# Last expert layer: the weights of the first product stand in the array in parts of 128 and 48 columns, copied per block on VectorE

### What does this kernel compute?

```python
logits = xf @ gate_w.T
topw, topi = jax.lax.top_k(jax.nn.softmax(logits, axis=-1), 2)
topw = topw / (topw.sum(axis=-1, keepdims=True) + 1e-20)
wdense = jnp.zeros((T, 8)).at[jnp.arange(T)[:, None], topi].set(topw)
hg = jnp.einsum('th,ehi->eti', xf, wg)          # h = 128, i = 176
hu = jnp.einsum('th,ehi->eti', xf, wu)
eo = jnp.einsum('eti,eih->eth', jax.nn.silu(hg) * hu, wd)
y = jnp.einsum('te,eth->th', wdense, eo)
shared = jax.nn.silu(xf @ swg) * (xf @ swu) @ swd
return (y + shared).reshape(B, S, H)
```

### What was edited?

For `moe3` the roles in the first product are swapped: the expert's weights are the stationary operand and the block's 128 rows the moving one, so that the hidden values come out with features on partitions. 352 weight columns are split into 128 and 48 for gate and for up, four matmuls of 128 moving columns; the 48 of the gate stand in column positions 64 to 111 and the 48 of up in 0 to 47. The stationary operand is read at a fixed address: VectorE reads the expert's number into a register and copies the block's 128 x 352 weights into one of two buffers (`stage`). Silu and the gate product are each two instructions, over 128 and over 48 partitions. The two transposes and ScalarE's copy of them are gone, and the second product is cut 128 + 48 instead of 88 + 88, with its weights laid out accordingly (seven loads instead of six). The semaphore `b_t2` counts no `moe3` blocks any more, hence `TURNED0`.

```diff
-        m_down, at = carve(at, MC, 2 * E, D)
+        M1 = MI - P
+        M_DOWN0, M_DOWN1 = at, at + E * D
+        m_down0, at = carve(at, P, E, D)
+        m_down1, at = carve(at, P, E, D)
...
+        stage = hb
...
+        b_w = sem("b_w")
...
+        DIRECT = ('moe3',)
+        STAGED0 = {"moe0": 0, "moe3": 0}
+        TURNED0 = {"moe0": 0, "shared": NBLOCKS["moe0"], "moe3": NBLOCKS["moe0"] + TILES}
...
+                    elif kind == "moe3":
+                        pe.wait_ge(b_w, b + STAGED0[kind] + 1)
+                        for rows, at, from_ in ((slice(0, P), 0, 0), (slice(0, P), 2 * P, MI), (slice(64, 64 + M1), P, P), (slice(0, M1), P, MI + P)):
+                            r = mm(psS[rows, q % 2, at:at + P], stage[q % 2][:, from_:from_ + rows.stop - rows.start], xbT[q % 2],
+                                   start=True, stop=True)
                     else:
-                        w = FF if kind == "moe0" else 2 * MI
+                        w = FF
                         r = mm(psS[:, q % 2, 0:w], xbT[q % 2], expert_w[:, ds(expert(q, b) * w, w)], start=True, stop=True)
...
                 def down(q, b):
-                    pe.wait_ge(b_hc, k + 1)
+                    if kind in DIRECT:
+                        pe.wait_ge(b_hd, k + 1)
+                    else:
+                        pe.wait_ge(b_hc, b + TURNED0[kind] + 1)
                     since(k - 1, b_ye, k)
+                    if kind == "moe3":
+                        mm(psC[:, 0:D], hbT[q % 2][:, 0:P], expert_w[:, ds(e * D + M_DOWN0, D)], start=True, stop=False)
+                        mm(psC[:, 0:D], hbT[q % 2][0:M1, P:2 * P], expert_w[0:M1, ds(e * D + M_DOWN1, D)], start=False, stop=True)\
+                            .then_inc(b_m2, 1)
+                        held.pop(q, None)
+                        return
...
-                    if lo >= 0 and (hi is None or s < nb):
+                    if kind not in DIRECT and lo >= 0 and (hi is None or s < nb):
                         h_transpose(q, s)
...
+                    elif kind == "moe3":
+                        since(k - 2, b_hd, k - 1)
+                        act(gated[q % 2][:, 0:P], psS[:, q % 2, 0:P], ACT.Silu)
+                        act(gated[q % 2][0:M1, P:2 * P], psS[64:64 + M1, q % 2, P:2 * P], ACT.Silu).then_inc(b_sg, 1)
...
-                    if lo >= 0 and kind != "moe0" and (hi is None or s < nb):
+                    if lo >= 0 and kind == "shared" and (hi is None or s < nb):
                         h_copy(q, s)
...
+                def weights(q, b):
+                    k = b + b0
+                    e = v.value_load(blk[0:1, 1, ds(b, 1)], min_val=0, max_val=E - 1)
+                    since(k - 2, b_m1, k - 1)
+                    w = FF if kind == "moe0" else 2 * MI
+                    if b < 2:
+                        v.wait_ge(*((tern_ready, 2) if kind == "moe0" else (b_t2, TURNED0["moe3"])))
+                    nc.vector.tensor_copy(stage[q % 2][:, 0:w], expert_w[:, ds(e * w, w)]).then_inc(b_w, 1)
...
                 def gate(q, b):
                     v.wait_ge(b_sg, k + (1 - BLOCK0["shared"]))
+                    if kind == "moe3":
+                        since(k - 2, b_m2, k - 1)
+                        tt(hbT[q % 2][:, 0:P], gated[q % 2][:, 0:P], psS[:, q % 2, 2 * P:3 * P], ALU.mult)
+                        tt(hbT[q % 2][0:M1, P:2 * P], gated[q % 2][0:M1, P:2 * P], psS[0:M1, q % 2, P:2 * P], ALU.mult)\
+                            .then_inc(b_hd, 1)
+                        return
...
                 def step(q, s, lo=-2, hi=None):
                     if kind == "moe0" and lo >= 0 and (hi is None or s < nb):
                         h_copy(q, s)
+                    if kind in DIRECT and (hi is None or s + 2 < nb):
+                        weights((q + 2) % NX, s + 2)
                     if kind != "moe0" and lo >= -1 and (hi is None or s + 1 < nb):
                         gate((q + 1) % NX, s + 1)
```

More of the change, by code:

```diff
@@ L621, in _ @@
                                  (m_gu[:, :, MI:2 * MI], A["L3_ffn_wu"].rearrange("e h i -> h e i")),
-                                 (m_down, A["L3_ffn_wd"].rearrange("e (c p) h -> p (e c) h", p=MC)),
+                                 (m_down0, A["L3_ffn_wd"][:, 0:P].rearrange("e p h -> p e h")),
+                                 (m_down1[0:M1], A["L3_ffn_wd"][:, P:MI].rearrange("e p h -> p e h")),
                                  (s_gu[:, 0, :], A["L3_ffn_swg"]), (s_gu[:, 1, :], A["L3_ffn_swu"]),
@@ L875, in blocks @@
                 m = 0 if kind == "moe0" else 1
-                chunks, kk = {"moe0": (FT, P), "moe3": (2, MC), "shared": (4, MC)}[kind]
+                chunks, kk = {"moe0": (FT, P), "moe3": (2, None), "shared": (4, MC)}[kind]
                 held = {}
@@ L908, in h_transpose @@
                 def h_transpose(q, b):
-                    k = b + b0
-                    pe.wait_ge(b_hd, k + 1)
+                    k = b + TURNED0[kind]
+                    pe.wait_ge(b_hd, b + b0 + 1)
                     since(k - 2, b_hc, k - 1)
@@ L923, in down @@
                             w = s_down[:, f, :]
-                        elif kind == "moe0":
+                        else:
                             w = expert_w[:, ds(e * (FT * D) + (E * FF + f * D), D)]
-                        else:
-                            w = expert_w[0:MC, ds(e * (2 * D) + (E * 2 * MI + f * D), D)]
                         r = mm(psC[:, 0:D], hbT[q % 2][0:kk, f * P:(f + 1) * P], w, start=(f == 0), stop=(f == chunks - 1))
@@ L992, in moe @@
                 if kind == "moe3":
-                    pe.wait_ge(ld_moe3, 16 * 6)
+                    pe.wait_ge(ld_moe3, 16 * 7)
                     blocks("shared")
@@ L1194, in activate @@
                         act(hb[q % 2], psS[:, q % 2, :], ACT.Gelu).then_inc(b_hd, 1)
+                    elif kind == "moe3":
+                        since(k - 2, b_hd, k - 1)
+                        act(gated[q % 2][:, 0:P], psS[:, q % 2, 0:P], ACT.Silu)
+                        act(gated[q % 2][0:M1, P:2 * P], psS[64:64 + M1, q % 2, P:2 * P], ACT.Silu).then_inc(b_sg, 1)
                     else:
-                        n = 4 * MC if kind == "shared" else MI
+                        n = 4 * MC
                         since(k - 2, b_hd, k - 1)
@@ L1201, in h_copy @@
                     k = b + b0
-                    ac.wait_ge(b_t2, k + 1)
+                    ac.wait_ge(b_t2, b + TURNED0[kind] + 1)
                     since(k - 2, b_m2, k - 1)
-                    n = (4 if kind == "shared" else 2) * P
+                    n = 4 * P
                     act(hbT[q % 2][0:MC, 0:n], psH[q % 2][0:MC, 0:n], ACT.Copy).then_inc(b_hc, 1)
@@ L1832, in h_copy @@
                     nc.vector.tensor_copy(hbT[q % 2], psH[q % 2][:, :]).then_inc(b_hc, 1)
+                if kind in DIRECT:
+                    v.wait_ge(r_tab, (0 if kind == "moe0" else 1) + 1)
+                    v.wait_ge(*((ld_moe0, 16 * 9) if kind == "moe0" else (ld_moe3, 16 * 7)))
+                def weights(q, b):
[6 more added lines that the diff above has]
+                    nc.vector.tensor_copy(stage[q % 2][:, 0:w], expert_w[:, ds(e * w, w)]).then_inc(b_w, 1)
                 def gate(q, b):
@@ L1836, in gate @@
                     v.wait_ge(b_sg, k + (1 - BLOCK0["shared"]))
[L1837 to L1840, removed]
+                    if kind == "moe3":
[4 more added lines that the diff above has]
+                        return
+                    kt = b + TURNED0[kind]
+                    since(kt - 2, b_t2, kt - 1)
+                    n = 4 * MC
+                    tt(hb[q % 2][:, 0:n], gated[q % 2][:, 0:n], psT[:, q % 2, 0:n], ALU.mult).then_inc(b_hd, 1)
                 def result(q, b):
```

### What did one profiled run look like?

The page is one execution under the profiler, slowest core; times in us unless marked ns, Lnnn a source line. Parts: engine busy times, 40 slices in busy tenths (PEclk is TensorE's granted clock), DMA queues, the critical chain, the costliest instruction groups (busy, mean ns, idle before and its releaser), DMA issues.

```text
span 674.6 us, 14918 instructions
## 1 busy us (share of the span) xinstructions
PE 536.6 (80%) x5105; PEld 411.1 (61%) x5105; DVE 377.6 (56%) x1120; ACT 294.5 (44%) x621; POOL 355.1 (53%) x373
## 2 busy tenths in 40 slices
PE   3789997764799639878998799588886689999990
PEld 2657786633577525755777666377775668756650
DVE  2828878880244367665777325657767853234443
ACT  2146654121333103226776343577664245455540
POOL 0488855363144442348975224588773377145560
PEclk9859998655799958888999589789989589999995
DMA  7490000039322097000000000448440123122326
GB/s 184 96 251 2 2 2 5 1 58 146 59 56 53 14 236 110 1 1 1 3 2 3 1 0 1 62 64 126 66 64 1 41 75 92 45 54 71 80 55 187
DMA packets 86382, 40.06 MB, mean 59 GB/s; under 512 B 48560, under 2 KB 82543, under 8 KB 86310
## 3 DMA queue, kind: packets, MB, share of 16 engines
q1 hardware_dynamic: 77478, 30.66, 21.9%
q0 software_dynamic: 3584, 6.36, 3.1%
q10 hardware_dynamic: 5248, 2.11, 2.2%
HBM read 28.99 MB, written 10.11 MB: 58 GB/s over the span
## 4 chain that ended last, share of the span: by engine, by line
PE 51%; DVE 12%; POOL 11%; issue 11%; DMA 7%; ACT 6%; SPq 3%; POOLq 0%; DVEq 0%; ACTq 0%
PE psC L928 6%; PE psS L905 5%; PE psT L355 5%; PE psO L725 4%; PE psL L355 4%; POOL work L1297 3%; PE psS L819 3%; PE psS L684 3%; PE psT L835 3%; PE psC L725 3%; DMA work<-dispatched 3%; PE psO L355 3%; ACT pT L1073 3%; PE psS L701 2%; POOL results L1395 2%
## 5 line engine op out<-in xcount | busy, mean ns | idle before, releaser
L1297 POOL TENSOR_TENSOR work<-work,mx 128x1024 f32<-128x1024 f32 x48 | 90.5, 1905 | 43.9 <-DVE mx L1558 43.9
L1395 POOL DMA_INDIRECT results<-work x64 | 62.1, 970 | 94.5 <-DVE work L1849 76.6
L928 PE MATMUL psC<-expert_w,hT 128*128 (+2 forms) x480 | 70.9, 284 | 2.2 <-DVE work L1849 1.7
L1073 ACT ACTIVATE pT<-psT 128x512 f32<-128x512 f32 x96 | 52.9, 595 | 31.4 <-PE psT L355 31.2
L928 PEld LDWEIGHTS psC<-expert_w,hT 88*128 88x128 f32 (+1 forms) x480 | 59.7, 191 | 7.5 <-issue 3.8
L1395 POOL DMA_INDIRECT dispatched<-pay,slot x48 | 48.0, 1000 | 30.2 <-DVE slot L1795 16.5
L355 PE MATMUL psT<-first_tab,work 128*128 128x128 f32 x384 | 56.3, 295 | 8.5 <-ACT work L1066 8.4
L1066 ACT ACTIVATE work<-work 128x1024 f32<-128x1024 f32 x48 | 50.9, 1061 | 17.5 <-POOL work L1297 17.4
L905 PE MATMUL psS<-expert_w,xnF 128*128 x128 | 58.1, 536 | 0.0
L355 PEld LDWEIGHTS psT<-first_tab,work 128*128 128x128 f32 x384 | 47.7, 152 | 15.0 <-ACT work L1066 12.9
L1558 DVE TENSOR_REDUCE mx<-work 128x16 f32<-128x1024 f32 x48 | 56.1, 1209 | 0.2
(11 more groups left out here) (307 smaller groups left out, 1264.2 us busy)
## 6 DMA issues: line engine op xcount, KB each, us to landing
pay<-in_fside_Bx16xSxS SPq DMA_DIRECT2D x32, 256.0 KB, 5.6
work<-dispatched SPq DMA_DIRECT2D x64, 65.0 KB, 1.9
pay<-results SPq DMA_DIRECT2D x12, 256.0 KB, 4.6
expert_w<-in_L_ffn_W SPq DMA_DIRECT2D x1, 2048.0 KB, 8.9
expert_w<-in_L_ffn_W SPq DMA_DIRECT2D x8, 256.0 KB, 7.0
dispatched<-pad_row SPq DMA_DIRECT2D x17, 65.0 KB, 1.7
tok_in<-batch_scratch ACTq DMA_DIRECT2D x2, 512.0 KB, 8.6
results<-work POOLq DMA_INDIRECT x64, 2.2
```

Of the source, the lines that this page charges most:

```text
L928: r = mm(psC[:, 0:D], hbT[q % 2][0:kk, f * P:(f + 1) * P], w, start=(f == 0), stop=(f == chunks - 1))
L1073: act(pT[i % 2][:, 4 * half:4 * half + 4, :].rearrange("p j q -> p (j q)"), psT[:, half, :], ACT.Copy).then_inc(a_pc, 1)
L1297: nc.gpsimd.tensor_tensor(sc[m], sc[m], mx[m][:, :].unsqueeze(2).broadcast_to([P, H, S]), ALU.subtract).then_inc(a_sub, 1)
L1395: nc.gpsimd.indirect_dma_start(dst, bass.IndirectOffsetOnAxis(ap=places, axis=0), src, None, bounds_check=limit, oob_is_err=False).then_in ...
```

### How long did it take before?

| | |
|---|---|
| time, median of 3 runs | 666.45 us (666.24 to 677.23) |
| the profiled execution | 676.4 us, span 674.6 us |
| busy over the span | PE 536.6 us, PEld 411.1, DVE 377.6, ACT 294.5, POOL 355.1 |
| L905 PE, first product, all expert layers, x128 | 58.1 us busy, 536 ns mean |
| L701 PE, attention scores, K = 32 rows, 64 columns, two column halves, x384 | 29.8 us busy, 420 ns mean |
| L1395 POOL, scatter of results, x64 | 62.1 us busy, 970 ns mean |
| 604 to 614 us: PE, DVE, ACT, POOL busy | 10.00, 4.23, 5.98, 5.83 us |
| 634 to 644 us: PE, DVE, ACT, POOL busy | 10.00, 4.50, 5.79, 6.21 us |
| L1395 POOL, first and last scatter of the 40 routed blocks start at | 593.26 and 658.56 us |

### Faster or slower?

Run time went up by 2.6%.

The changed kernel took 687.55 us (median of 4 runs, 683.51 to 692.56), against 669.74 us for the kernel before beside it. The ratio is 1.026, with a 95% interval of 1.0198 to 1.0319: slower, though whether by more than 2% is left just open, and above the forecast range of 661 to 678 us. The profiled execution took 683.51 us, with a span of 681.7 us. The profiled execution of the kernel before was a slow one (676.4 us), but its extra time lies ahead of the routed blocks (the shared experts' last result starts at 587.35 us there and at 578.94 in the trace after), and from 588 to 654 us the granted clock is 1.00 in both traces, so the blocks can be compared.

A forecast was written before the change was run, and what follows sets the result against it. TensorE and GpSimd were taken to limit routed blocks together at 1.50 us; 40 blocks times about 0.08, less some 1.5 us of refilled waits, gave about +2 us: 668 us, 8 in 10 between 661 and 678.

The forecast's parts named there:

- the loop: Routed blocks: first product, two activations, two gates and result, then down, said to close at about 1.55 us.
- TensorE's 1.32 to 1.54 us: TensorE's time per routed block after the change: 0.65 plus 0.67 to 0.89 for the first product.
- The overlap of the two narrow parts: First product: two matmuls of 48 weights overlap in different column halves, giving about 0.67 us instead of about 0.89.
- a second limit near 1.5 us beside TensorE: Routed blocks before: GpSimd keeps TensorE's pace of 1.50 us, so little of TensorE's saving can reach the end.
- the scatter's fixed 1.50 us: GpSimd in the routed blocks: a 0.97 us scatter with 0.53 us of issue before it, 1.50 us a block.
- the strongest way to the slower side: Register load and its waits hold VectorE to 2.0 us a block, about 682 us; slower by over 2% had 0.10.
- at most 0.52: VectorE's copy of 352 weight columns per routed block was allowed at most about 0.52 us.
- 7 down to waits: Between first and last scatter, 7 of 65.3 us are waits, mainly for loads; some 1.5 us refilled by slower blocks.

### Why was the prediction wrong?

**The main cause.** The change made a block of the routed experts take 2.00 us instead of 1.50, and 40 blocks cost about 14 of the 17.8 us between the first and last scatter (78.9 us against 65.3); about 2 more lie in the way into these blocks. Two things do it together. The first is a ring of waits between TensorE and VectorE: second product 0.91 us, 0.10 over to VectorE, two gate products 0.40, result 0.34, 0.25 back, which sum to 2.00. In the last blocks, where TensorE has no input transpose and no first product left, its second products still start 2.00 us apart, and it sits idle 1.11 us for the result. The second is the narrow weights: with parts of 48 columns or rows between those of 128, TensorE's own stream needs 1.90 us a block. With the result put ahead of the gate on VectorE, which opens the ring, the period fell to 1.895 us only; with all weights of full width (the added 80 columns and rows unrelated to the layer) it fell to 1.815, held by the ring; with both it was 1.546, as in the kernel before, and the kernel took 668.7 us, 1.002 times the kernel before (0.999 to 1.005).

**The step that failed first: the ring.** The prediction let the loop run through first product, two activations, two gates, result and second product and closed it at about 1.55 us, without giving its terms. The ring that held is another one, of 2.00 us. Before, the gate wrote a buffer that only the transposes read, and the second product read a copy. With transposes and copy gone, the gate writes the second product's operand directly, so the gate of a block waits until the second product two blocks earlier has read it; the result that frees the single accumulation buffer stands behind this gate on VectorE, and the next second product behind the result. The removed copy had been what kept the two apart. The diff shows it as one line, the gate's new wait on `b_m2`, and the trace after shows it as 24.8 us of VectorE waiting for the second product in 31 blocks, 0.8 us each, where before it waited for the activation.

**The second step that failed: TensorE's 1.32 to 1.54 us.** TensorE's block was to take that long, from 0.65 for the second product and input transpose and 0.67 to 0.89 for the first product. The first product's four parts did take 0.89; the other two took 1.01 instead of 0.65. The overlap of the two narrow parts, on which the lower end was built, is real: four instructions in 0.43 us. But the forecast priced the narrow matmuls and not the changes between narrow and full ones. In the stream without the ring (VectorE's result put ahead of the gate), input transpose, first and second product take 0.17, 0.89 and 0.84 us, sum 1.90. With full-width weights as well they take 0.11, 0.89 and 0.46, sum 1.46, although the first product there does four full parts without overlap. So the narrow form costs 0.44 us a block net; had it kept the 0.11 us an instruction and the overlap (0.11 + 0.67 + 0.46 = 1.24), it would have been 0.66 less, or about 0.16 for each of the four switches between 128 and 48, an estimate from these rows and a mean of four that were not measured singly. That the switches cost it, and not the narrow instructions, is read from the neighbours: four narrow instructions together take 0.43 us, while the second product's part of 128 rows, the same instructions in both kernels, takes 0.42 us with narrow parts around it (631.81 to 632.23) and 0.24 without (631.84 to 632.08). For the part of 48 rows itself the two can't be told apart. Nor does every change of shape cost as much: the kernel before goes from transposes of 88 columns to a second product of 88 rows and on to 128 by 128, and these seven instructions take 0.89 us (622.49 to 623.38), 0.13 each. The Trainium skill, page TensorEngine Tiling (Array Packing), section Key Properties, says that changing the tiling mode, and not just the tile, drains the engine. The trace agrees, in that the second product's two parts take 0.83 us in 128 and 48 rows and 0.55 in 128 and 128. Whether columns and rows cost the same was not tried.

**What was right, and what only met the number.** The transposes' removal took work off TensorE, and with both causes removed the kernel only came level (1.546 us from scatter to scatter in both), as a second limit near 1.5 us beside TensorE would have it. That this limit is the scatter's fixed 1.50 us is not shown: the last scatters of the kernel before, with no wait for a result, start 1.36 us apart:

```profile
655.84 0.97 POOL L1395 DMA_INDIRECT results<-work  x1 [0.39 <-issue]
657.20 0.97 POOL L1395 DMA_INDIRECT results<-work  x1 [0.39 <-issue]
```

The prediction named about 2.0 us a block, with 682 us, as the strongest way to the slower side, but for a cause that isn't there: a VectorE held by its register load. That the number met the measured 2.00 is a coincidence. VectorE's register load is 0.30 us on its queue, while the gates run, and the copy is 0.34 us where at most 0.52 was allowed (columns: duration ns least, median, most; first and last start):

```profile
L1868 DVEq TENSOR_LOAD <-blk x40: 299/303/544, 579.0 to 656.2; - x40
```

```profile
L1873 DVE COPY hT<-expert_w x40: 343/344/345, 580.1 to 656.9; 128x352 f32 x40
```

With the copy cut to one column and no register load (a kernel that leaves out the expert's weights) it took 687.7 us in a single run, and 2.007 us from scatter to scatter, as slow as with them. VectorE is busy 26.9 us of the 50 from 594 to 644 us, so it is never full; what counts is the order of its work. Of the 65.3 us between the first and last scatter before, the prediction put 7 down to waits, for loads above all, and some of them to be refilled. They did nearly vanish: 39 gaps of 2.00 us are 78.2 of the 78.9, and no wait for a load is left from 592 to 655 us. The slower beat took much more than that.

### What carries over to other kernels?

When a change removes a copy between two engines, write down for the buffer that is now shared who waits until it is free, and add up each closed ring of waits, and in it also the work that merely stands in between in an engine's order (here the two gates ahead of the result), and not only each engine's busy time. Where two pieces of work wait for the same product, the one that frees a single accumulation buffer belongs first; here that was worth 0.11 us a block alone, and the rest only together with wider weights. And matmuls cut to a narrow remainder (128 + 48) are not priced by their columns: count the changes between full and narrow parts in a block, and measure equal parts (88 + 88) or a part padded with zeros beside them.

### What did the runs show of the hardware?

- At a granted clock of 1.00, matmuls of this float32 kernel follow one another every 0.11 us at 128 moving columns while all weights have 128 rows and columns. With parts of 48 between them the second product of four instructions took 0.84 us instead of 0.46, both read where the ring is open. A part of 48 rows widened to 128 was thus cheaper than the part itself. Four instructions of 88 rows, in the kernel before, took 0.54 us.
- Two products of 48 weight columns, standing in different halves of the array, overlap: four instructions in 0.43 us, of 0.27 to 0.31 each. The Trainium skill, page TensorE: Matmul & The Clock Gate, section Part 3: Packing small matmuls — row/col tiling, states this overlap for outputs in different column groups. The trace agrees. It did not pay here: with weights of full width and no overlap TensorE's block was 0.44 us shorter.
- VectorE copied 128 x 352 float32 from SBUF to SBUF in 344 ns, while VectorE's product with an output of the same shape, which has two operands and reads one of them from an accumulation buffer, took 521 ns. What each of the two differences costs was not tried.
